# The order of the first loads: the transposed x of the first graph at the head of SyncE's queue, the first weight and a issued by ScalarE

## What was changed

The loads of w0 and of a leave SyncE's list, so that the transposed x of graph 0 is its first transfer. ScalarE issues a and then w0, in this order, ahead of its wait for w0 and its first copy. Nothing else differs.

```diff
@@ SyncE's program
-            load(w0_in[:], w0.rearrange("p (c f) -> p c f", c=CT), w0_loaded)
-            load(a_row[:], a.rearrange("(o r) f -> o (r f)", o=1), a_loaded)
             load(xT_in[0], xT[0].rearrange("(c p) n -> p c n", p=P), xT_loaded[0])
             load(adjT_in[0], by_node(adjT, 0), adjT_loaded[0])
             load(xT_in[1], xT[1].rearrange("(c p) n -> p c n", p=P), xT_loaded[1])
@@ ScalarE's program
+            act.dma_start(a_row[:], a.rearrange("(o r) f -> o (r f)", o=1)).then_inc(a_loaded, LDMA)
+            act.dma_start(w0_in[:], w0.rearrange("p (c f) -> p c f", c=CT)).then_inc(w0_loaded, LDMA)
             act.wait_ge(w0_loaded, LDMA)
             act.copy(w0_hi[:], w0_in[:]).then_inc(w0_hi_made, 1)
             split_hi(0)
```

## The computation

```python
# layer 0: softmax over axis 1, one head
Wh = x @ W                              # W: 256 x 256, float32
s_i, s_j = Wh @ a[:256, 0], Wh @ a[256:, 0]
e = leaky(s_i[:, :, None] + s_j[:, None, :])
e = where(adj > 0, e, -9e15)
h = leaky(softmax(e, axis=1) @ Wh)
x = layernorm(x + h)
# layer 1: 8 heads of 32 features
q, k, v = x @ Wq.T, x @ Wk.T, x @ Wv.T
attn = softmax(where(adj != 0, q @ k.T / sqrt(32), -inf), axis=-1)
c = attn @ v
gate = sigmoid(concatenate([c, x]) @ Wg.T + bg)
x = layernorm(x + gate * x + (1 - gate) * c)
```

## Baseline

| | us |
|---|---|
| time, median of 3 runs (lowest to highest) | 169.68 (169.38 to 170.28) |
| time of the profiled execution | 168.01 |
| its span on the slowest core (core 7), from the first to the last instruction | 166.2 |
| spans of all cores | 161.6 to 166.2 |
| TensorE busy | 147.6 (89%) |
| VectorE busy | 123.8 (75%) |
| ScalarE busy | 77.5 (47%) |
| GpSimd busy | 73.6 (44%) |
| first load issued by SyncE (w0, 256 KB) | at 0.73 |
| transposed x, two loads of 512 KB, median from issue to landing | 8.8 |
| transposed adj, two loads of 1024 KB, median from issue to landing | 11.8 |

### One profiled run, no edit

One profiled execution on the slowest core, in us unless ns is written; L12 is line 12 of the kernel. 1 busy time (PEld: TensorE's weight loads), 2 busy tenths in 40 slices (PEclk: granted clock), 3 DMA queues, 4 the chain that ended last, 5 costly groups with the idle time before them and its releaser, 6 DMA issues.

```text
span 166.2 us, 2282 instructions; the slowest of 8 cores (161.6 to 166.2 us)
## 1 busy us (share of the span) xinstructions
PE 147.6 (89%) x769; PEld 97.0 (58%) x769; DVE 123.8 (75%) x300; ACT 77.5 (47%) x149; POOL 73.6 (44%) x85
## 2 busy tenths in 40 slices
PE   4999999899939499899999999849999999999850
PEld 4589899777639275567433542126447576643740
DVE  0369892697499958898754988985789386999592
ACT  3215971603633214374664647507454456662722
POOL 2304370260487240000049999899419300574621
PEclk9999999999987959999999999975999999999997
DMA  4899998100699500699900000000000000000213
GB/s 111 146 336 310 301 313 279 57 0 0 166 231 229 137 0 0 174 208 234 207 7 4 0 0 4 6 0 0 0 0 4 4 0 0 0 2 4 90 36 126
DMA packets 9665, 15.48 MB, mean 93 GB/s; under 512 B 949, under 2 KB 3253, under 8 KB 9654
## 3 DMA queue, kind: packets, MB, share of 16 engines
q1 hardware_dynamic: 9654, 15.34, 34.6%
HBM read 7.87 MB, written 1.05 MB: 54 GB/s over the span
## 4 chain that ended last, share of the span: by engine, by line
PE 54%; DVE 22%; DMA 7%; POOL 5%; issue 4%; ACT 4%; SPq 1%; POOLq 1%; DVEq 0%
PE s_ps L456 10%; DMA att<-in_xT 7%; PE work_ps L421 6%; PE av_ps L504 6%; PE st_ps L485 6%; PE st_ps L475 5%; DVE s_ps L1040 3%; DVE probs L1090 3%; DVE mixing L1105 2%; PE work_ps L546 2%; PE misc_ps L411 2%; PE s_ps L411 2%; PE work_ps L475 2%; PE work_ps L485 2%; PE st_ps L374 2%
## 5 line engine op out<-in xcount | busy, mean ns | idle before, releaser
L1040 DVE CUSTOM_DVE_ANT_0 s_ps<-s_ps,mask_q 128x512 f32<-128x512 f32 x64 | 44.3, 702 | 14.2 <-PE s_ps L456 14.0
L1282 POOL TENSOR_TENSOR probs<-probs 128x512 f32<-128x512 f32 x28 | 35.3, 1292 | 32.2 <-PE av_ps L504 31.2
L856 ACT ACTIVATE probs<-st_ps 128x512 f32<-128x512 f32 x50 | 28.8, 598 | 33.0 <-PE st_ps L485 27.5
L456 PE MATMUL s_ps<-k_stack,q_stack 96*128 96x512 f32 x64 | 28.5, 455 | 4.6 <-DVE row_max L1040 4.5
L485 PE MATMUL st_ps<-q_stack,k_stack 98*128 98x512 f32 x50 | 28.6, 592 | 0.0
L456 PEld LDWEIGHTS s_ps<-k_stack,q_stack 96*128 96x128 f32 x64 | 12.8, 204 | 16.7 <-DVE row_max L1040 6.9
L475 PE MATMUL st_ps<-mask_k,ident_bf 128*128 128x512 bf16 x44 | 17.7, 401 | 0.1
L504 PE MATMUL av_ps<-probs,v 128*32 128x512 f32 x128 | 16.8, 603 | 0.0
L475 PEld LDWEIGHTS st_ps<-mask_k,ident_bf 128*128 128x128 bf16 x44 | 4.3, 99 | 13.9 <-ACT probs L856 9.0
L1090 DVE TENSOR_TENSOR probs<-probs 128x2048 f32<-128x2048 f32 (+1 forms) x4 | 8.9, 2219 | 3.0 <-PE av_ps L504 2.6
L485 PEld LDWEIGHTS st_ps<-q_stack,k_stack 98*128 98x128 f32 x50 | 10.5, 211 | 0.5
(11 more groups left out here) (195 smaller groups left out, 314.4 us busy)
## 6 DMA issues: line engine op xcount, KB each, us to landing
q_stack<-q_parts SPq DMA_DIRECT2D x12, 256.0 KB, 4.3
k_stack<-xs SPq DMA_DIRECT2D x12, 256.0 KB, 5.6
probs<-in_adjT SPq DMA_DIRECT2D x2, 1024.0 KB, 11.8
adj_in<-in_adj SPq DMA_DIRECT2D x2, 1024.0 KB, 15.5
att<-in_xT SPq DMA_DIRECT2D x2, 512.0 KB, 8.8
y<-in_x SPq DMA_DIRECT2D x2, 512.0 KB, 16.0
out_x<-out_sb SPq DMA_DIRECT2D x4, 256.0 KB, 2.2
w_in<-in_w SPq DMA_DIRECT2D x1, 256.0 KB, 3.3
```

The costliest lines, as they stand in the source:

```text
L456: pe.matmul(s_ps[:, tile % 2, :], q_stack[0:96, n, s, qt * P:(qt + 1) * P], k_stack[0:96, n, s, :], start=True, stop=True).then_inc(s_read ...
L856: act.activation(probs[:, kt, h4, :], st_ps_of(tile), ACT.Exp, scale=SCALE).then_inc(probs_ready, 1)
L1040: dve.tensor_tensor_reduce(s_ps[:, tile % 2, :], s_ps[:, tile % 2, :], mask_q[:, n, i % NT, :], 1.0, 2 * MASKED, ALU.add, ALU.max, row_max ...
L1282: last = pool.tensor_tensor(probs[:, kt, h4], probs[:, kt, h4], probs[:, kt - 1, h4], ALU.add)
```

## Forecast, written ahead of the run

The prediction took the kernel to be bound at the start by graph 0's chain over a and w0 and by the arrival of graph 1's transposed x. Only the latter gained, about -0.25 us of 169.68, giving 169.4 us, within 168.6 and 170.4.

## Measured

The edit cost 2.9% of the run time.

The changed kernel took 172.89 us (median of 4 executions, 172.63 to 173.15), the kernel before 169.98 us beside it: 1.0294 of the time before, 95% interval 1.0211 to 1.0377. It is slower, by 2.9 us or 1.7% going by the two medians, and by 2.9% going by the ratio. The profiled execution of the changed kernel took 173.03 us. The one of before had taken 168.01 us, 2 us less than its median, so the two spans (171.2 and 166.2 us) lie further apart than the medians.

A forecast was written before the change was run, and what follows sets the result against it.

The forecast's parts named there:

- W0 may come up to 2.7 us later for nothing, and will come 1 to 1.5 us later: Graph 0's start: w0 arrived at about 4.09 us, VectorE needs it at 6.80; sharing transfer engines with x delays it.
- The strongest way to the other side: Graph 0's start: ScalarE issues w0 late, it lands at about 7.86 us, VectorE starts 1.06 us late; about 170.5 us.
- The price of a late start: Start of wa on VectorE: 1.06 us late, partly absorbed by TensorE's 0.25 us of idle time; kernel about 170.5 us.
- An earlier x of graph 0 gains nothing, and a does not bind: Graph 0's start: x's high part is ready before VectorE can take it, 0.35 us slack; spreading of a waits for no load.
- X of graph 1 comes 0.3 to 0.9 us earlier, worth at most 0.25 us: Graph 1's transposed x moves from SyncE's fifth issue to its third; TensorE had idled only 0.25 us for it.

## Looking back

### Why the prediction was wrong

The main cause: w0, moved from the head of SyncE's queue to ScalarE's queue, lands at 6.1 to 10.6 us instead of 3.4 to 4.1 us, as long as SyncE has more loads queued than x of graph 0. VectorE needs w0 at 6.80 us for wa, its product of w0 and a, and TensorE's first products wait for VectorE. On the latest cores wa starts up to 3.8 us late, TensorE idles and then runs its first products at half clock, and layer 0's first result comes at about 34.9 instead of 29.1 to 29.7 us. The slowest core sets the time: 172.89 us, 1.0294 (1.0211 to 1.0377) of before.

- *W0 may come up to 2.7 us later for nothing, and will come 1 to 1.5 us later.* The slack was right: three cores with w0 at 6.1 to 6.4 us began wa at 6.80 us and lost nothing. The delay is the step that failed: it was mis-sized. Measured, it was 2.1 to 6.9 us, different on each core. The prediction gave no source for its 1 to 1.5 us, and took w0 to compete with x of graph 0 alone. With SyncE's later loads held back until w0 was there, w0 landed by 6.66 us on all cores, still from ScalarE's queue; so it was those loads that made the tail (8.39 to 10.61 us on the three latest cores of the changed kernel). And the time of eight cores is set by the latest w0, not by the typical one.
- *The strongest way to the other side: w0 lands behind x at 7.86 us, VectorE starts 1.06 us late, 170.5 us.* This already lay outside the stated range of 168.6 to 170.4 us. The mechanism was the one that came about, but with a bound taken from where x had landed, and that bound holds only in one queue: with all loads in SyncE's queue and x first, w0 landed by 7.38 us on all cores and the kernel was not measurably slower (0.9946 of the time before, 0.9869 to 1.0023). From the second queue w0 came as late as 10.61 us.
- *The price of a late start was reckoned as the wait alone.* TensorE's clock was missing from it, so the prediction put it at nothing without a reason. Two cores with nearly the same delay show it: in the changed kernel, with w0 at 9.18 us and 2.69 us of idle time, graph 0's products ran at half clock and the first result came at 35.05 us; with six more warm-up products, w0 at 8.96 us and 1.08 us of idle time, they ran at full clock and it came at 31.72 us. The clock was 3.13 us of that. With the longer warm-up the changed kernel took 1.0044 of the time before (0.9990 to 1.0097).
- *An earlier x of graph 0 gains nothing, and a does not bind.* Both right. On the cores where w0 was in time, VectorE still began the low part of x at 9.35 us, and TensorE the spreading of a at 4.57 or 4.58 us, as before. With only a moved to ScalarE, wa started at 6.80 us on all cores, and the kernel took 170.33 beside 169.97 us.
- *X of graph 1 comes 0.3 to 0.9 us earlier, worth at most 0.25 us.* It came 0.8 to 2.1 us earlier on the three cores with a timely w0, more than forecast, and graph 1's first product, at 17.27 to 17.30 us on these cores before, came at 16.92 to 17.37 us: little or nothing, as forecast.

That a late wa is enough is shown by the kernel before with its loads untouched and VectorE held back until 11.37 us: 179.69 us, with half clock behind the idle time on every core. That the other loads cost nothing here is seen on the three cores with a timely w0: their first result came at 29.20 to 29.65 us, as before. What stays open is how ScalarE's queue came to be served so late and so unevenly. The runs show that it needs SyncE's later loads. Full DMA engines alone do not explain it: on the core with the latest w0 they were busy 0.32 to 0.73 of the time from 5 to 10 us. Whether the making of the descriptors (the lists of addresses that the DMA engines work through), the memory or something else held it up, none of the runs tells.

### What to carry to other kernels

In one queue w0 landed in a narrow range: at 3.4 to 4.1 us at the head, at 5.5 to 7.4 us behind 512 KB. In a second queue, with megabytes outstanding in the first, it landed anywhere from 6.1 to 10.6 us. Put the load that the longest chain needs first, not the largest one, and move a load to another queue only if its slack covers the worst core. When a wait ahead of TensorE grows, price the clock as well as the wait, and see whether warm-up products can run until the first real ones start; here six more of them brought the changed kernel back to 1.0044 of the time before.

### What the runs showed of the hardware

- Two queues on one core did not share evenly: w0's 256 KB, issued at 1.26 us, landed anywhere from 6.13 to 10.61 us on eight cores that ran the same program, and 28 of its queue's 146 packets on one core ran between 8 and 11 us. From 5 to 10 us that core's DMA engines were busy 0.32 to 0.73 of the time.
- TensorE kept half clock while it was busy: on the slowest core the granted clock was 0.50 from 15 to 21 us with TensorE busy throughout; the idle time ahead of that had been 2.60 us. How long it kept half clock did not follow the idle time: after 4.12 us on another core of the same execution the clock was back at 1.00 by 19 us, 4 us after the first product, and after 2.60 us only by 22 us, 9 us after it.
- The granted clock of a row can read 1.00 where products take longer: on the core with w0 at 8.39 us the first six took 2.93 us, and 1.66 and 1.67 us on two others, with 1.00 in the rows of all three.
- VectorE's low part of x took longer beside GpSimd's: 2.35 us for its two instructions with GpSimd at work on its own two, and 1.28 us without.
